# Tile 10 of adj loaded and used as the fourth, the projection of x behind the fifth tile

## The chip, the cores and the metric

The kernel runs on one core of one Trainium2 chip. The metric is device time in microseconds, from the first to the last instruction of one execution with what the runtime adds around it. Before the change the median of three runs is 238.44 us (238.04, 238.44, 240.01).

## The reference

adj is a 1354 x 1354 matrix of numbers from 0 to 1 with few nonzero entries away from the diagonal, x is 1354 x 64. With d the row sums of A, the reference computes

```python
S = A * dinv[:, None] * dinv[None, :]          # dinv = 1/sqrt(row sums)
P = I + t[0] * S + t[1] * S @ S                # t = sigmoid(theta)
S = P * d2inv[:, None] * d2inv[None, :]        # dinv again, of P's row sums
S = S * (rank of each entry in its row < 4)    # four largest of each row stay
out = layernorm(x + (S @ x) @ W.T + b)
```

Nearly all of the arithmetic is the square S @ S. It must be exact enough to pick the right four entries of each row.

## The kernel before, in words

**Tiles.** The 1354 rows are 11 tiles (T = 11) of 128 partitions, the last, tile 10, of 74 rows. `A` holds adj in fp32. Each tile divided by its row sums is split into two fp16 parts, `RH` (hi) and `RL` (lo: what the fp16 rounding left). `RT` holds their transposes in 22 blocks of 128 columns: ten of hi, then twelve of lo with the last 74 columns of hi and lo mixed in, so that the last, short block is not mostly empty (columns N to NL of `RL`, written by three small GpSimd copies for each tile, L241 to L243, semaphore `mixed_ready`).

**Products.** For an output tile i, `products(place, i, m, k)` (L554) adds the part of the sum that comes from tile k: three terms for k < 10 (hi x hi, lo x hi and hi x lo), two for k = 10. Each term has one stationary block of `RT` and 1354 moving columns in three matmuls of 512, 512 and 330. For k = 10 both terms use mixed blocks, and the moving rows of tile 10 have to stand twice in its 128 partitions: two DMAs (L211, L212) copy 54 rows of `RH` under tile 10's rows and 20 rows into `RL`; both report on `dup_landed`. A product with k = 10 waits for it.

**Stages.** Output tiles 0 and 1 are computed together while adj still arrives: TensorE takes k = 0, 1, 2, ... in turn (L583 to L607), k = 10 last, and transposes tiles 0 and 1 itself into PSUM (`tp`, L544), from which VectorE copies them to `RT` (L392). Tiles 2 to 10 are transposed by DMA from SP's queue (L183, L185). Then TensorE computes i = 2 to 9 with all eleven k, then tile 10 in five column pieces. There are two accumulators (`acc`, place 0 and 1): for tile i, product i - 2 must have been taken out by ScalarE (`take_product`, L304), which in turn waits for one of three `prod` slots, hence for the pick of i - 3 (`picked`).

**Preparing a tile.** ScalarE sums it (L260), VectorE takes the reciprocal (L367), the hi part is made by ScalarE (L268), or by VectorE for tiles 0, 2, 5 and 8 (L373), and the lo part by VectorE (L379, semaphore `lo_ready`). These follow each other on their engines in the order in which they are written.

**Column scales.** VectorE forms sums over all of `A` twice (L410). Each needs a row vector that SP first stores to DRAM and then sends to every partition (`to_every_partition`, L187; tensors `row_a`, `row_b`). The first pick of four entries needs the third such vector. The order on SP's queue is the order in which its function is written; DMA_TRANSPOSEs stand among these transfers.

**Projection.** y = x W.T is computed by TensorE from `xt_sb` and `wt_sb` (L571), written to DRAM by ScalarE's queue and gathered by row at the end.

Of the kernel before, what the change touches and what calls it, by code (L numbers as in the profile page):

```python
# [6 lines left out]
def build_poly_top4_gnn(nc, x, x_t, adj, theta, w_t, b, out):  # L7
# [32 lines left out]
    FILLS = [(0, 0, 8, 0), (0, 8, 16, 0), (1, 0, 8, 2), (1, 8, 16, 2), (0, 16, BH + BL, 3), (1, 16, BH + BL, 4)]  # L40
# [6 lines left out]
    WARM_UP = 12  # L47
    Y_CUTS = (5, 8)
# [3 lines left out]
    with ctx:  # L52
# [51 lines left out]
        y_acc = acc[:, 1, 0:T * C]  # L104
# [22 lines left out]
        tp_ready = sem("tp_ready")  # L127
        tp_copied = sem("tp_copied")
# [31 lines left out]
        def hi_of(t):  # L160

            if t in HI_BY_VECTOR:
                return hi_own, HI_BY_VECTOR.index(t) + 1
            return hi_ready, len([u for u in range(t + 1) if u not in HI_BY_VECTOR])

        @block.sync
        def _(sp):
            for t in range(T):
                sp.dma_start(A[0:rows(t), t, :], adj[t * P:t * P + rows(t), :]).then_inc(adj_landed[t], 16)
                if t == 0:  # L170
                    sp.dma_start(xt_sb, x_t[:, :]).then_inc(small_landed, 16)
                    sp.dma_start(wt_sb, w_t[:, :]).then_inc(small_landed, 16)
# [3 lines left out]
            def transpose_by_dma(i):  # L176

                n = P if i < T - 1 else PITCH - (T - 1) * P
                sp.wait_ge(lo_ready, i + 1)
                sp.wait_ge(mixed_ready, i + 1)  # L180
# [28 lines left out]
            sp.wait_ge(lo_ready, T)  # L209
            sp.wait_ge(mixed_ready, T)  # L210
            sp.dma_start(RH[LAST:P, T - 1, :], RH[0:K1, T - 1, :]).then_inc(dup_landed, 16)  # L211
            sp.dma_start(RL[LAST:K2, T - 1, 0:N], RH[K1:LAST, T - 1, :]).then_inc(dup_landed, 16)  # L212
            transpose_by_dma(6)
            transposed(range(5, 7))
            to_every_partition(1, row_b)
            for i in range(7, T):
                transpose_by_dma(i)
            transposed(range(7, T))
# [11 lines left out]
        def _(pool):  # L230
# [25 lines left out]
        def _(act):  # L256
# [6 lines left out]
            def hi_part(t):  # L263
                if t in HI_BY_VECTOR:
                    return
                m = rows(t)
                act.wait_ge(rd_ready, t + 1)
                nc.scalar.activation(RH[0:m, t, :], A[0:m, t, :], ACT.Copy,  # L268
                                     scale=rdS[0:m, t:t + 1]).then_inc(hi_ready, 1)
# [4 lines left out]
            row_sum(1)  # L274
            hi_part(1)

            for t in range(2, T):
                row_sum(t)
                if t == 3:

                    act.wait_ge(y_ready, T)
                    nc.scalar.activation(y_sb[:, 0:(T - 1) * C], y_acc[:, 0:(T - 1) * C], ACT.Copy).then_inc(y_copied, 1)
                    nc.scalar.activation(y_sb[0:LAST, (T - 1) * C:T * C], y_acc[0:LAST, (T - 1) * C:T * C],
                                         ACT.Copy).then_inc(y_copied, 1)
                if t > 2:
                    hi_part(t - 1)
# [4 lines left out]
            hi_part(T - 1)  # L291
# [6 lines left out]
            act.wait_ge(y_copied, 2)  # L298
# [46 lines left out]
        def _(dve):  # L345
# [18 lines left out]
            def reciprocal_sum(t):  # L364
                m = rows(t)
                dve.wait_ge(sums_ready, t + 1)
                nc.vector.reciprocal(rdS[0:m, t:t + 1], dS[0:m, t:t + 1]).then_inc(rd_ready, 1)  # L367

            def lo_part(t):
                m = rows(t)  # L370
                if t in HI_BY_VECTOR:
                    dve.wait_ge(rd_ready, t + 1)
                    nc.vector.tensor_scalar(RH[0:m, t, :], A[0:m, t, :], rdS[0:m, t:t + 1], None,  # L373
                                            ALU.mult).then_inc(hi_own, 1)

                if 1 < t < T - 1:
                    reciprocal_sum(t + 1)
# [4 lines left out]
                if t <= 1:  # L382
                    reciprocal_sum(t + 1)

            reciprocal_sum(0)
            for t in range(T):
                lo_part(t)

                for f, (i, b0, b1, after) in enumerate(FILLS):
                    if t == after:  # L390
                        dve.wait_ge(tp_ready, f + 1)
                        nc.vector.tensor_copy(RT[:, b0:b1, i * P:(i + 1) * P],  # L392
                                              tp[:, f % 2, 0:(b1 - b0) * P].rearrange("p (b c) -> p b c", c=P)
                                              ).then_inc(tp_copied, 1)
                if t == T - 2:
# [141 lines left out]
        def _(pe):  # L537
            pe.wait_ge(ident_ready, 1)

            with pe.Fori(0, WARM_UP):  # L540
                for _ in range(4):
                    nc.tensor.matmul(acc[:, 1, 0:P], ident[:, :], ident[:, :], start=True, stop=True)  # L542

            def transpose_blocks(f):  # L544

                t, b0, b1, _ = FILLS[f]
                if f >= 2:
                    pe.wait_ge(tp_copied, f - 1)
# [5 lines left out]
            def products(place, i, m, k, chunks=CHUNKS):  # L554

                if k < T - 1:
                    terms = [(P, k, RH), (P, k, RL), (P, BH + k, RH)]
                else:
                    terms = [(P, BH + BL - 2, RH), (K2, BH + BL - 1, RL)]
                for n, (rows_k, block_k, moving) in enumerate(terms):  # L560
                    for a, z_ in chunks:
                        last = nc.tensor.matmul(acc[0:m, place, a:z_], RT[0:rows_k, block_k, bass.ds(i * P, m)],  # L562
                                                moving[0:rows_k, k, a:z_],
                                                start=k == 0 and n == 0, stop=k == T - 1 and n == len(terms) - 1)
                return last

            def project(tiles):

                for t in tiles:
                    m = rows(t)  # L570
                    nc.tensor.matmul(y_acc[0:m, t * C:(t + 1) * C], xt_sb[:, t * P:t * P + m], wt_sb,  # L571
                                     start=True, stop=True).then_inc(y_ready, 1)

            pe.wait_ge(small_landed, 32)
            project(range(Y_CUTS[0]))
            pe.wait_ge(*hi_of(0))
            transpose_blocks(0)
            project(range(*Y_CUTS))
            pe.wait_ge(lo_ready, 1)
            transpose_blocks(1)  # L580
            project(range(Y_CUTS[1], T))

            pe.wait_ge(tp_copied, 2)  # L583
            products(0, 0, P, 0)
            pe.wait_ge(lo_ready, 2)
            transpose_blocks(2)
            transpose_blocks(3)
            products(0, 0, P, 1)
            pe.wait_ge(lo_ready, 3)
            products(0, 0, P, 2)  # L590
            pe.wait_ge(tp_copied, 4)
            pe.wait_ge(y_copied, 2)
            for k in range(3):
                products(1, 1, P, k)
            pe.wait_ge(mixed_ready, 2)
            transpose_blocks(4)
            transpose_blocks(5)
            for k in range(3, T):
                pe.wait_ge(lo_ready, k + 1)
                if k == 6:  # L600
                    pe.wait_ge(tp_copied, len(FILLS))
                if k == T - 1:
                    pe.wait_ge(dup_landed, 32)
                last0 = products(0, 0, P, k)
                last1 = products(1, 1, P, k)
            last0.then_inc(acc_ready, 1)
            last1.then_inc(acc_ready, 1)  # L607

            with pe.Fori(2, T - 2, 2) as i:
                for h in range(2):  # L610
                    pe.wait_ge(prod_ready, i + (h - 1))
                    pe.wait_ge(rt_ready, i + (h - 1))
                    for k in range(T):
# [3 lines left out]
            for c, (g, a, z_) in enumerate(LAST_CHUNKS):  # L617

                pe.wait_ge(prod_ready, T - 2 + g if c < len(LAST_CHUNKS) - 1 else T + 1)
                for k in range(T):  # L620
# [25 lines left out]
```

## Time and profile before

| | |
|---|---|
| Median of three runs | 238.44 us |
| Span of the profiled execution | 237.8 us |
| TensorE busy | 217.9 us, 92% |
| VectorE busy | 159.5 us, 67% |
| ScalarE busy | 49.0 us, 21% |
| GpSimd busy | 74.0 us, 31% |
| adj, 10 tiles of 677 KB | 9.9 us from issue to landing (median) |

The profile is of one execution, whose own time is given by its span from the first to the last instruction; it is 0.6 us below the median. A line of a timeline begins with the start and the length in us. The bracket at its end says how long the engine had been idle, and what released it. SPq rows are DMAs that SP issues: their length is what issuing took, not the transfer. Where TensorE is busy without a gap its work sets the time; where another engine idles, that costs nothing unless somebody waits for it.

### The profile page before, as it was taken

Reading aid. Unit: us, or ns where it says so; the run is one execution under the profiler, and the core shown is the slowest. Engines: PE = TensorE matmul, PEld = TensorE weight load, DVE = VectorE, ACT = ScalarE, POOL = GpSimd, SP = SyncE. Lnnn points to the kernel's source line nnn. Section 1 sums busy time; section 2 is a strip of 40 time slices with the busy share of each in tenths; the row PEclk is TensorE's granted clock in tenths of the full one; section 3 lists DMA queues with packets and bytes.
Section 4 is the critical chain, followed back from the end, with each engine's and each line's share of the span. In section 5 each row is a group of like instructions: output and inputs, shape, how many; then the busy total and the mean of one; then the engine's idle time right before and its main releaser. Section 6 shows DMA issues by size and latency. Waiting matters only on the chain.

```text
span 237.8 us, 3364 instructions
## 1 busy us (share of the span) xinstructions
PE 217.9 (92%) x1234; PEld 119.4 (50%) x1234; DVE 159.5 (67%) x280; ACT 49.0 (21%) x62; POOL 74.0 (31%) x84
## 2 busy tenths in 40 slices
PE   7899999959999999999999999999999999999400
PEld 6755555524555555555555555555555555767300
DVE  0792687219962999289999999990680590499732
ACT  4598099304002000001200200200200200400000
POOL 4363098100000000007546646644033023014080
PEclk9769999997999999999999999999999999999965
DMA  7999199791008970510001001001000000001010
GB/s 205 393 416 265 61 187 199 126 233 39 0 5 200 211 145 0 137 39 16 17 17 22 18 19 23 17 19 21 0 11 17 0 11 19 0 6 30 0 18 7
DMA packets 33424, 18.82 MB, mean 79 GB/s; under 512 B 30873, under 2 KB 30881, under 8 KB 33413
## 3 DMA queue, kind: packets, MB, share of 16 engines
q1 hardware_dynamic: 30505, 16.94, 31.8%
q0 software_dynamic: 1536, 1.40, 3.0%
q10 hardware_dynamic: 1372, 0.35, 0.7%
q8 instruction: 5, 0.08, 0.3%
q14 instruction: 6, 0.05, 0.1%
HBM read 11.54 MB, written 0.71 MB: 52 GB/s over the span
## 4 chain that ended last, share of the span: by engine, by line
PE 72%; DVE 7%; DMA 6%; issue 5%; SPq 3%; ACT 2%; POOL 2%; POOLq 1%; DVEq 0%
PE acc L562 69%; DVE RL L379 3%; POOL row_b L251 2%; DMA prod<-wt_dram 2%; DMA RL<-RH 2%; PE acc L571 2%; SPq L185 1%; DMA row_b<-y_scratch,idx 1%; PE tp L551 1%; ACT RH L268 1%; SPq L192 1%; DVE RH L373 1%; DVE idx L464 1%; DVE prod L450 1%; POOLq L52 1%
## 5 line engine op out<-in xcount | busy, mean ns | idle before, releaser
L562 PE MATMUL acc<-RH,RT 128*128 128x512 f16 (+4 forms) x735 | 159.5, 347 | 2.4 <-DMA RL<-RH 2.4
L562 PEld LDWEIGHTS acc<-RH,RT 128*128 (+2 forms) x735 | 72.5, 101 | 65.8 <-issue 4.7
L562 PE MATMUL acc<-RL,RT 128*128 128x512 f16 (+7 forms) x385 | 96.2, 347 | 0.0
L251 POOL DMA_INDIRECT row_b<-y_scratch,idx x44 | 51.4, 1168 | 138.0 <-DVE idx L464 127.9
L562 PEld LDWEIGHTS acc<-RL,RT 128*128 (+4 forms) x385 | 38.5, 100 | 33.5 <-issue 1.3
L450 DVE SCALAR_TENSOR_TENSOR prod<-A,c,prod 128x1354 f32<-128x1354 f32 x10 | 16.1, 1613 | 26.7 <-ACT prod L311 26.7
L311 ACT ACTIVATE prod<-acc,t1s 128x1354 f32<-128x1354 f32 x10 | 13.9, 1386 | 95.6 <-PE acc L562 83.1
L410 DVE SCALAR_TENSOR_TENSOR row_b<-A,row_a 128x1354 bf16<-128x1354 f32 (+1 forms) x11 | 16.5, 1566 | 9.4 <-DMA row_a<-col_scratch 9.4
L457 DVE TENSOR_TENSOR prod<-prod,row_a 128x1354 f32<-128x1354 f32 (+4 forms) x15 | 17.9, 1192 | 5.7 <-DMA row_a<-col_scratch 5.2
L410 DVE SCALAR_TENSOR_TENSOR row_a<-A,row_b 128x1354 bf16<-128x1354 f32 (+1 forms) x11 | 16.5, 1565 | 6.8 <-DMA row_b<-col_scratch 6.8
L379 DVE SCALAR_TENSOR_TENSOR RL<-A,rdS,RH 128x1354 f16<-128x1354 f32 (+1 forms) x11 | 18.1, 1646 | 1.9 <-ACT RH L268 1.9
L464 DVE FIND_INDEX8 idx<-top,prod 128x8 uint32<-128x1354 f32 (+1 forms) x11 | 17.2, 1562 | 0.0
L477 DVE SCALAR_TENSOR_TENSOR row_b<-row_b,wgt 128x64 f32<-128x64 f32 (+1 forms) x44 | 12.5, 283 | 6.2 <-DMA row_b<-y_scratch,idx 5.1
L502 DVE MAX8 top<-prod 128x8 f32<-128x1354 f32 x10 | 15.7, 1572 | 0.3
L317 ACT ACTIVATE std<-mv,eps 128x1 f32<-128x1 f32 (+1 forms) x11 | 3.2, 292 | 60.4 <-DVE mv L487 60.4
L260 ACT ACTIVATE RH<-A 128x1354 f16<-128x1354 f32 (+1 forms) x11 | 14.5, 1321 | 4.8 <-DMA A<-adj_dram 4.8
L268 ACT ACTIVATE RH<-A,rdS 128x1354 f16<-128x1354 f32 (+1 forms) x7 | 9.9, 1416 | 7.0 <-DVE rdS L367 7.0
L241 POOL COPY RL<-RH 128x54 f16<-128x54 f16 (+1 forms) x11 | 3.9, 351 | 19.3 <-DVE RH L373 14.1
L242 POOL COPY RL<-RH 128x74 f16<-128x74 f16 (+1 forms) x11 | 9.4, 853 | 0.0
L392 DVE COPY RT<-tp 128x1024 f16<-128x1024 f16 (+1 forms) x6 | 3.8, 641 | 7.4 <-PE tp L551 7.4
L243 POOL COPY RL<-RH 128x20 f16<-128x20 f16 (+1 forms) x11 | 8.4, 759 | 0.0
L542 PE MATMUL acc<-ident 128*128 128x128 f16 x48 | 4.9, 295 | 1.6 <-POOL ident L233 1.6
(68 smaller groups left out, 65.2 us busy)
## 6 DMA issues: line engine op xcount, KB each, us to landing
A<-adj_dram SPq DMA_DIRECT2D x10, 677.0 KB, 9.9
row_a<-col_scratch SPq DMA_DIRECT2D x2, 677.0 KB, 5.1
row_b<-y_scratch,idx POOLq DMA_INDIRECT x44, 2.5
row_b<-col_scratch SPq DMA_DIRECT2D x1, 677.0 KB, 4.4
A<-adj_dram SPq DMA_DIRECT2D x1, 391.4 KB
prod<-xt_dram SPq DMA_DIRECT2D x1, 338.5 KB, 5.1
y_scratch<-prod ACTq DMA_DIRECT2D x1, 320.0 KB
row_b<-x_dram SPq DMA_DIRECT2D x1, 320.0 KB
```

Source lines behind the costliest of these rows:

```text
L251: pool.indirect_dma_start(z[0:m, i % 2, k, :], None, y_dram[:, :], bass.IndirectOffsetOnAxis(ap=idx[0:m, i % 2, k:k + 1], axis=0)).then_in ...
L260: nc.scalar.activation(RH[0:m, t, :], A[0:m, t, :], ACT.Copy, scale=1.0 / S, accum_out=dS[0:m, t:t + 1]).then_inc(sums_ready, 1)
L268: nc.scalar.activation(RH[0:m, t, :], A[0:m, t, :], ACT.Copy, scale=rdS[0:m, t:t + 1]).then_inc(hi_ready, 1)
L311: nc.scalar.activation(prod[0:m, s, :], acc[0:m, g, 0:N], ACT.Copy, scale=t1s[0:m, :]).then_inc(prod_ready, 1)
L379: nc.vector.scalar_tensor_tensor(out=RL[0:m, t, 0:N], in0=A[0:m, t, :], scalar=rdS[0:m, t:t + 1], in1=RH[0:m, t, :], op0=ALU.mult, op1=ALU ...
L410: nc.vector.scalar_tensor_tensor(out=halves[0:m, h, :], in0=A[0:m, t, :], scalar=1.0, in1=row[0:m, :], op0=ALU.mult, op1=ALU.mult, accum_o ...
L450: then(nc.vector.scalar_tensor_tensor(out=prod[:, s, :], in0=A[:, i, :], scalar=c0[:, i:i + 1], in1=prod[:, s, :], op0=ALU.mult, op1=ALU.add))
L457: then(nc.vector.tensor_tensor(prod[0:m, s, a:z_], prod[0:m, s, a:z_], row_a[0:m, a:z_], ALU.mult))
L464: nc.vector.max_index(idx[0:m, i % 2, :], top[0:m, :], prod[0:m, s, :]).then_inc(picked, 1)
L477: ins = nc.vector.scalar_tensor_tensor(out=o[0:m, s, :], in0=z[0:m, s, k, :], scalar=wgt[0:m, s, k:k + 1], in1=src, op0=ALU.mult, op1=ALU.add)
L502: then(nc.vector.max(top[0:P, :], prod[:, i % SLOTS, :]))
L562: last = nc.tensor.matmul(acc[0:m, place, a:z_], RT[0:rows_k, block_k, bass.ds(i * P, m)], moving[0:rows_k, k, a:z_], start=k == 0 and n = ...
```

## The change

Four things are done.

- SP loads the tiles in the order 0, 1, 2, 10, 3, ..., 9 (`ORDER`; `at[t]` is the place of tile t in it, from 1). xt and wt come behind all of adj. Sums, hi, lo and mixed columns follow that order.
- The two copies that double tile 10's rows are issued before all transposes by DMA; tile 10 is transposed between tiles 3 and 4, and tiles 6 to 9 before the second row vector.
- The 11 matmuls of the projection stand behind k = 4 and write to `tp`'s banks. y is taken by ScalarE after its last hi part, in three pieces.
- At the start, ScalarE copies the first eight transposed blocks. TensorE issues single terms for tiles 0 and 1 as their operands become ready. The identity matmuls ahead are 64 and not 48, in loops of eight, and eight more stand behind the first transposes.

```diff
+    ORDER = [0, 1, 2, T - 1] + list(range(3, T - 1))
+    at = {t: n + 1 for n, t in enumerate(ORDER)}
-    WARM_UP = 12
+    WARM_UP = 8
+    WARM_ON = 8
...
-        y_acc = acc[:, 1, 0:T * C]
+        y_acc = [tp[:, h, :].bitcast(fp32) for h in range(2)]
...
-            for t in range(T):
+            for t in ORDER:
                 sp.dma_start(A[0:rows(t), t, :], adj[t * P:t * P + rows(t), :]).then_inc(adj_landed[t], 16)
-                if t == 0:
-                    sp.dma_start(xt_sb, x_t[:, :]).then_inc(small_landed, 16)
-                    sp.dma_start(wt_sb, w_t[:, :]).then_inc(small_landed, 16)
+            sp.dma_start(xt_sb, x_t[:, :]).then_inc(small_landed, 16)
+            sp.dma_start(wt_sb, w_t[:, :]).then_inc(small_landed, 16)
...
-            for i in range(NT, 6):
+            sp.wait_ge(lo_ready, at[T - 1])
+            sp.wait_ge(mixed_ready, at[T - 1])
+            sp.dma_start(RH[LAST:P, T - 1, :], RH[0:K1, T - 1, :]).then_inc(dup_landed, 16)
+            sp.dma_start(RL[LAST:K2, T - 1, 0:N], RH[K1:LAST, T - 1, :]).then_inc(dup_landed, 16)
+            for i in (2, 3, T - 1, 4, 5):
                 transpose_by_dma(i)
             transposed(range(NT, 5))
             to_every_partition(0, row_a)
...
-            transpose_by_dma(6)
-            transposed(range(5, 7))
+            for i in range(6, T - 1):
+                transpose_by_dma(i)
+            transposed(range(5, T))
             to_every_partition(1, row_b)
...
+            act.wait_ge(tp_ready, 1)
+            nc.scalar.activation(RT[:, 0:8, 0:P], tp[:, 0, :].rearrange("p (b c) -> p b c", c=P),
+                                 ACT.Copy).then_inc(first_fill, 1)
             hi_part(1)
...
             reciprocal_sum(0)
-            for t in range(T):
+            own_hi(0)
+            lo_part(0)
+            reciprocal_sum(1)
+            fill(1)
+            lo_part(1)
+            fill(2)
+            reciprocal_sum(2)
+            own_hi(2)
+            fill(3)
+            lo_part(2)
+            for n in range(3, T):
+                t = ORDER[n]
+                if n == 3:
+                    reciprocal_sum(t)
+                if t in HI_BY_VECTOR:
+                    own_hi(t)
+                if n < T - 1:
+                    reciprocal_sum(ORDER[n + 1])
                 lo_part(t)
...
+            transpose_blocks(0)
+            for _ in range(WARM_ON):
+                idle_matmul()
+            pe.wait_ge(first_fill, 1)
+            product(0, 0, P, 0, 0)
+            pe.wait_ge(lo_ready, at[0])
+            product(0, 0, P, 0, 1)
...
-            for k in range(3, T):
-                pe.wait_ge(lo_ready, k + 1)
+            for k in (2, 3, T - 1, *range(4, T - 1)):
+                pe.wait_ge(*hi_of(k))
+                pe.wait_ge(lo_ready, at[k])
                 if k == T - 1:
+                    pe.wait_ge(tp_copied, len(FILLS) - 1)
                     pe.wait_ge(dup_landed, 32)
                 last0 = products(0, 0, P, k)
                 last1 = products(1, 1, P, k)
+                if k == 4:
+                    pe.wait_ge(small_landed, 32)
+                    for t in range(T):
+                        m, c = rows(t), t % YH * C
+                        nc.tensor.matmul(y_acc[t // YH][0:m, c:c + C], xt_sb[:, t * P:t * P + m], wt_sb,
+                                         start=True, stop=True).then_inc(y_ready, 1)
```

Where the queue of SP begins, the rows stood like this before (`A<-adj_dram` of 74 partitions is tile 10, `prod<-xt_dram` and `prod<-wt_dram` are xt and wt, `th` and `b_row` theta and b):

```order
L169 DMA A<-adj_dram 128x1354
L171 DMA prod<-xt_dram 64x1354
L172 DMA prod<-wt_dram 64x64
L169 DMA A<-adj_dram 128x1354 x9
L169 DMA A<-adj_dram 74x1354
L173 DMA th<-theta_dram 128x2
L174 DMA b_row<-b_dram 128x64
L183 DMA_TRANSPOSE RT<-RH 128x10x128
L185 DMA_TRANSPOSE RT<-RL 128x12x128
```

After the change, in the same place:

```order
L173 DMA A<-adj_dram 128x1354 x3
L173 DMA A<-adj_dram 74x1354
L173 DMA A<-adj_dram 128x1354 x7
L174 DMA prod<-xt_dram 64x1354
L175 DMA prod<-wt_dram 64x64
L176 DMA th<-theta_dram 128x2
L177 DMA b_row<-b_dram 128x64
L209 DMA RH<-RH 54x1354
L210 DMA RL<-RH 20x1354
L186 DMA_TRANSPOSE RT<-RH 128x10x128
L188 DMA_TRANSPOSE RT<-RL 128x12x128
```

Seven full tiles now stand behind the 74-row tile. The two copies, which before were issued behind `row_a<-col_scratch`, stand right behind b.

On TensorE, behind k = 3, the matmuls for output tiles 0 and 1 (the first row is the first of k = 10) now read:

```order
L586 MATMUL acc<-RH,RT 128x512 [waits tp_copied,dup_landed,lo_ready,hi_ready]
L586 MATMUL acc<-RH,RT 128x512
L586 MATMUL acc<-RH,RT 128x330
L586 MATMUL acc<-RL,RT 128x512 x2
L586 MATMUL acc<-RL,RT 128x330
L586 MATMUL acc<-RH,RT 128x512 x2
L586 MATMUL acc<-RH,RT 128x330
L586 MATMUL acc<-RL,RT 128x512 x2
L586 MATMUL acc<-RL,RT 128x330
L586 MATMUL acc<-RH,RT 128x512 [waits lo_ready,hi_ready]
```

The wait for `dup_landed` has moved from the last of the eleven k to the fifth, with six tiles and the projection queued behind it.

## Rows read from the trace of the kernel before

**Rows 1.** Page, busy us, share of the span, instructions.

```profile
PE 217.9 (92%) x1234; PEld 119.4 (50%) x1234; DVE 159.5 (67%) x280; ACT 49.0 (21%) x62; POOL 74.0 (31%) x84
```

**Rows 2.** Timeline of TensorE: start, length, what, idle before and releaser.

```profile
7.06 1.33 PE L571 MATMUL acc<-prod 64*128 64x64 f32 x10 [0.61 <-DMA prod<-wt_dram]
...
12.31 1.31 PE L562 MATMUL acc<-RH,RT 128*128 128x512 f16 x3
...
49.59 0.74 PE L562 MATMUL acc<-RH,RT 128*128 128x512 f16 x3
52.73 0.74 PE L562 MATMUL acc<-RH,RT 128*128 128x512 f16 x3 [2.40 <-DMA RL<-RH]
...
56.40 1.03 PE L562 MATMUL acc<-RH,RT 128*128 128x512 f16 x3
57.27 0.73 PE L562 MATMUL acc<-RL,RT 128*128 128x512 f16 x3
...
111.88 0.73 PE L562 MATMUL acc<-RH,RT 128*128 128x512 f16 x3
```

**Rows 3.** Busy by stretch: engines, then PEclk, DMA share, GB/s.

```profile
54.00:55.00 1.00, 1.00 (x5) 0.33 (x3) 1.00 (x1) 0.56 (x1) 0.00 (x0) 0.50 0.51 98
```

**Rows 4.** Busy by stretch, for its last two columns, DMA share and GB/s.

```profile
19.00:20.00 1.00, 1.00 (x7) 0.50 (x6) 0.39 (x1) 1.00 (x2) 0.45 (x1) 1.00 1.05 423
22.00:23.00 1.00, 1.00 (x7) 0.47 (x6) 0.00 (x0) 0.70 (x2) 0.00 (x0) 1.00 0.13 54
30.00:31.00 1.00, 1.00 (x7) 0.51 (x6) 1.00 (x1) 1.00 (x2) 1.00 (x1) 1.00 0.05 5
```

**Rows 5.** DMA issues, KB and us to landing; the first two of adj's line.

```profile
L169 SPq DMA_DIRECT2D A<-adj_dram x11: 329/432/586, 0.7 to 7.1; - x11
DMA to landing us min/median/max: 3.9/9.9/22.9
...
A<-adj_dram SPq DMA_DIRECT2D x1, 391.4 KB
b_row<-b_dram SPq DMA_DIRECT2D x1, 32.0 KB, 18.0
th<-theta_dram SPq DMA_DIRECT2D x1, 1.0 KB, 22.2
```

**Rows 6.** Timeline of SP's queue: start and length of issuing.

```profile
7.45 5.91 SPq L173 DMA_DIRECT2D th<-theta_dram  x1
13.40 1.40 SPq L174 DMA_DIRECT2D b_row<-b_dram  x1
...
31.51 1.37 SPq L183 DMA_TRANSPOSE RT<-RH  x1
...
43.53 2.17 SPq L192 DMA_DIRECT2D col_scratch<-col_t  x4
46.86 0.35 SPq L196 DMA_DIRECT2D row_a<-col_scratch  x1
47.32 0.87 SPq L211 DMA_DIRECT2D RH<-RH  x1
48.23 0.76 SPq L212 DMA_DIRECT2D RL<-RH  x1
```

**Rows 7.** Timeline of ScalarE and VectorE, and two groups of the page.

```profile
4.65 1.33 ACT L260 ACTIVATE RH<-A 128x1354 f16<-128x1354 f32 x1 [2.41 <-DMA A<-adj_dram]
8.42 1.33 ACT L260 ACTIVATE RH<-A 128x1354 f16<-128x1354 f32 x1 [2.34 <-DMA A<-adj_dram]
52.38 1.57 DVE L410 SCALAR_TENSOR_TENSOR row_b<-A,row_a 128x1354 bf16<-128x1354 f32 x1 [9.40 <-DMA row_a<-col_scratch]
106.72 1.39 ACT L311 ACTIVATE prod<-acc,t1s 128x1354 f32<-128x1354 f32 x1 [12.52 <-DVE idx L464]
...
L379 DVE SCALAR_TENSOR_TENSOR RL<-A,rdS,RH 128x1354 f16<-128x1354 f32 (+1 forms) x11 | 18.1, 1646 | 1.9 <-ACT RH L268 1.9
L268 ACT ACTIVATE RH<-A,rdS 128x1354 f16<-128x1354 f32 (+1 forms) x7 | 9.9, 1416 | 7.0 <-DVE rdS L367 7.0
```

More of the change, by code:

```diff
@@ L236, in _ @@
             pool.wait_ge(cleared, 1)
-            for t in range(T):
+            for t in ORDER:
                 m, c = rows(t), N - LAST
@@ L381, in lo_part, with fill @@
                                                ).then_inc(lo_ready, 1)
[L382 to L395 removed]
+            def fill(f):
+                i, b0, b1 = FILLS[f]
+                dve.wait_ge(tp_ready, f + 1)
+                nc.vector.tensor_copy(RT[:, b0:b1, i * P:(i + 1) * P],
+                                      tp[:, f % 2, 0:(b1 - b0) * P].rearrange("p (b c) -> p b c", c=P)
+                                      ).then_inc(tp_copied, 1)
+            reciprocal_sum(0)
+            own_hi(0)
[8 more added lines that the diff above has]
+            lo_part(2)
+            for n in range(3, T):
+                t = ORDER[n]
[5 more added lines that the diff above has]
+                    reciprocal_sum(ORDER[n + 1])
+                lo_part(t)
+                if n < 5:
+                    fill(n + 1)
+                if n == T - 2:
                     dve.wait_ge(D_ready, 1)
@@ L538, in _, with idle_matmul @@
             pe.wait_ge(ident_ready, 1)
+            def idle_matmul():
+                nc.tensor.matmul(acc[:, 1, 0:P], ident[:, :], ident[:, :], start=True, stop=True)
             with pe.Fori(0, WARM_UP):
-                for _ in range(4):
-                    nc.tensor.matmul(acc[:, 1, 0:P], ident[:, :], ident[:, :], start=True, stop=True)
+                for _ in range(8):
+                    idle_matmul()
             def transpose_blocks(f):
-                t, b0, b1, _ = FILLS[f]
-                if f >= 2:
-                    pe.wait_ge(tp_copied, f - 1)
+                t, b0, b1 = FILLS[f]
+                if f == 2:
+                    pe.wait_ge(first_fill, 1)
+                elif f > 2:
+                    pe.wait_ge(tp_copied, f - 2)
                 for j in range(b0, b1):
@@ L552, in transpose_blocks @@
                 last.then_inc(tp_ready, 1)
-            def products(place, i, m, k, chunks=CHUNKS):
[L556 to L564, printed above, removed]
-                return last
@@ L567, in project, with terms @@
[L567 to L575, printed above, removed]
+            def terms(k):
+                if k < T - 1:
+                    return [(P, k, RH), (P, k, RL), (P, BH + k, RH)]
+                return [(P, BH + BL - 2, RH), (K2, BH + BL - 1, RL)]
@@ new lines, in product @@
+            def product(place, i, m, k, n, chunks=CHUNKS):
+                rows_k, block_k, moving = terms(k)[n]
+                for a, z_ in chunks:
+                    last = nc.tensor.matmul(acc[0:m, place, a:z_], RT[0:rows_k, block_k, bass.ds(i * P, m)],
+                                            moving[0:rows_k, k, a:z_], start=k == 0 and n == 0,
+                                            stop=k == ORDER[-1] and n == len(terms(k)) - 1)
+                return last
+            def products(place, i, m, k, chunks=CHUNKS):
+                for n in range(len(terms(k))):
+                    last = product(place, i, m, k, n, chunks)
+                return last
@@ L592, in _ @@
[L592 to L595, printed above, removed]
+            for _ in range(WARM_ON):
+                idle_matmul()
+            pe.wait_ge(first_fill, 1)
+            product(0, 0, P, 0, 0)
+            pe.wait_ge(lo_ready, at[0])
+            product(0, 0, P, 0, 1)
+            transpose_blocks(1)
+            pe.wait_ge(*hi_of(1))
+            product(0, 0, P, 1, 0)
+            pe.wait_ge(tp_copied, 1)
@@ new lines, in _ @@
+            product(0, 0, P, 0, 2)
+            product(0, 0, P, 1, 2)
+            transpose_blocks(2)
+            pe.wait_ge(lo_ready, at[1])
+            product(0, 0, P, 1, 1)
+            transpose_blocks(3)
+            pe.wait_ge(tp_copied, 2)
+            for k in range(2):
+                product(1, 1, P, k, 0)
+                product(1, 1, P, k, 1)
+            pe.wait_ge(tp_copied, 3)
+            for k in range(2):
+                product(1, 1, P, k, 2)
+            pe.wait_ge(mixed_ready, at[1])
@@ L612, in _ @@
                     pe.wait_ge(rt_ready, i + (h - 1))
-                    for k in range(T):
+                    for k in ORDER:
                         last = products(h, i + h, P, k)
@@ L619, in _ @@
                 pe.wait_ge(prod_ready, T - 2 + g if c < len(LAST_CHUNKS) - 1 else T + 1)
-                for k in range(T):
+                for k in ORDER:
                     last = products(g, T - 1, LAST, k, [(a, z_)])
```

68 lines of the change are left out of this document (24 added, 44 removed).

## The prediction

> **What bounds the kernel now.** I read the busy table first: TensorE is busy for 92% of the span [rows 1], so every microsecond it stands still, or works at half clock, is one of the run unless it is given back. Next comes TensorE's timeline [rows 2]. The start is identity matmuls, then the projection of x from 7.06; the first product is issued at 12.31. From there to 50.3 TensorE never stops. It then waits 2.40 us for the second of the two copies that double the rows of tile 10 (`RL<-RH`), the last tile of this stage. At 54 us the granted clock is 0.50, the 1.2 GHz level, [rows 3] where before the wait the engine had worked at full clock.
>
> Prices from the same rows. I call a triple one stationary block against the 1354 columns (512, 512, 330). From 57.27, the second triple of i = 2, to 111.88, the first of i = 5, lie 31 + 32 + 32 = 95 triples: 54.61 us, 0.575 each. The four triples from 52.73 to 56.40 took 3.67 and not 2.30, and the next 0.87 and not 0.575: the half clock cost 1.37 + 0.30 = 1.67 us. So the stage for i = 0 and 1 ends at 56.40, and stands 56.70 against one that leaves at full clock.
>
> The third view is the DMA share [rows 4]. While full tiles of adj land it is about 1 (423 GB/s). At 22 us it is 0.13 with 54 GB/s: two of 16 DMA engines. That is tile 10, 391 KB: it was issued at 7.1 and landed 22.9 us later, at 30.0 [rows 5]. theta (1 KB, issued 7.45) landed at 29.65 and b (issued 13.40) at 31.4 [rows 5, 6]: small transfers did not pass it. A transfer that uses the two slow engines waits until they are through with what SP queued before.
>
> The Trainium skill's DMA: Bandwidth & Descriptors, section "Why a DMA increments its semaphore by 16 and not by 1", says that the number of engines is the largest up to 16 that divides the outer dimension, counted from the lowest; that gives 2 for 74 rows, 9 for 54 and 10 for 20. By that rule, the trace agrees for 74 rows (0.13 of 16); for 54 and 20 no row here shows it.
>
> **The change, part by part.**
>
> *Start.* xt and wt leave the place behind tile 0. The reads of tiles 0 and 1 begin 3.77 us apart [rows 7]; at 423 GB/s a tile of 693 KB needs 1.64, I take 1.67. So xt and wt hold the queue for 2.1 us, and tile 1 lands at about 6.3, tile 2 at 8.0. The projection no longer stands before the first product. The first product now waits for one copy into RT by ScalarE; it should start near 9.2 instead of 12.31. I credit this with nothing at the end, because TensorE comes to a gate later, which is set by DMA. The longer warm-up and the 8 idle matmuls lie under tile 0's load and cost nothing; without that cover it is 8 x 0.1 us.
>
> *Tile 10 comes fourth.* It takes 30.0 - 21.7 = 8.3 us on its two engines, where 21.7 is tile 1 at 8.4 and eight tiles more at 1.67; its 401 kB at 54 GB/s are 7.4, and the start and end of the transfer fill the rest. The other fourteen engines run on, but each later tile has a share on the two. So tile 10 lands at 16.3, tile 3 at 17.9, tile 9 at 27.9, xt and wt at 30.0. All of this is as much work on the two engines as before, so they are through with it at the same time.
>
> *ScalarE and VectorE.* Sum of tile 10 from 16.3, of tile 3 from 17.9 to 19.4. The hi part of tile 10 follows to 20.6 (1.42 us), its lo part on VectorE to 22.2 (1.65), the sum of tile 4 (1.3) and the hi part of tile 3 to 23.3, and lo of tile 3 to 24.9 [rows 7]. TensorE has 18 triples for tiles 0 to 2, 10.4 us from 9.2, and some 3.5 more for 28 transposes and the half clock of the start (an estimate; before, the first ones took about 1.1 each): it is done near 23, waits for lo of tile 3, then needs 6 x 0.575 = 3.45 for tile 3: it reaches tile 10 at **28.4**.
>
> *The gate.* Tile 10's products wait for `dup_landed`. The two copies are issued at about 23, after lo and mixed columns of tile 10. They stand on SP behind tiles 3 to 9, xt, wt, theta and b. The sum: 30.0 for xt and wt, 1.4 for the tail to b (31.4 against 30.0), 0.2 for the copies themselves, which before landed at 52.59 while row_a's 677 KB ahead of them landed at 52.38 [rows 2, 6, 7]. **The copies land at 31.6.** From below: 29.0, if xt and wt at the end cost only their bytes (0.36 MB at 423 GB/s, 0.9) and the tail nothing. From above: 33.5, if they need the full 5.3 us that they took from issue to landing before, counted from tile 9's 27.9 plus about 0.3 of theta and b. I take 31.6, since it is built of the rows of these same transfers.
>
> By the Trainium skill's DMA: Bandwidth & Descriptors, "Anatomy of one DMA", one such copy costs about 2.0 us and its bytes at 436 GB/s. Its estimate for the two is 2.5 us from issue, 26 us in this run, so no wait at all; no row shows a copy on an idle queue, and the row of theta speaks against it here.
>
> *From the gate on.* TensorE stands 3.2 us, longer than the 2.40 that brought the half clock before, so I put the same 1.67 on it. It starts 0.14 after landing. Four triples for tile 10 and 36 for tiles 4 to 9 are 40 x 0.575 = 23.0. The projection now stands on the path with nothing behind which to hide: its first ten matmul records took 1.33 us [rows 2], so 22 take 2.9 (at half clock more). The lo parts of tiles 4 to 9 follow at ScalarE's pace of a sum and a hi part, 2.7 us a tile, until about 41, each before TensorE comes. Sum: 31.6 + 0.14 + 23.0 + 2.9 + 1.67 = 59.3, against 56.7 before: **+2.6 us.** The bounds 29.0 and 33.5 make it 0.0 and +4.5.
>
> *Order of thirds, copy by ScalarE, y in the banks of tp.* Hidden in front of the gate. y is stored only after the projection, which ends near 42; take_product(0) needs it at about 57. With those 15 us gone it would be a wait of its own.
>
> *SP's queue.* Before row_a now stand ten transposes, not eight, and both copies. Six took 31.51 to 43.53, 2.0 each [rows 6]; tile 10's are 80 columns wide of 128: 2 x 2.0 x 0.63 = 2.5, and the copies 0.8 of DMA time: row_a comes **3.3 us later**, and with it both sums over A and the first pick. Who waits: ScalarE takes product 3 from 106.72 to 108.11 [rows 7], and TensorE starts i = 5 at 111.88. The slack was 3.77. After: 111.4 against 111.88 + 2.6. No wait.
>
> All later work is TensorE's and moves as a block. The profiled span is 237.8, 0.6 under the median of 238.44; 238.44 + 2.6 = **241.1**.
>
> **The rivals.**
>
> *A, forecast (chance 0.62).* The gate is late, 239 to 242.9, centre 241.1.
>
> *B, no change.* The copies are not held by the two engines and land by 28.4, 5.3 us after an issue at 23. Then TensorE runs on from 24.9: 46 x 0.575 + 2.9 = 29.4, to 54.3, 2.4 early. But i = 5 would start at 109.5, and product 3 is taken at 111.4: it waits 1.9, and 0.5 of the gain is left: 237.9. For it: the DMA engines are mostly idle then. Against it: theta and b at 29.65 and 31.4. Chance 0.18.
>
> *C, faster: the same, with SP's chain no later than 1.4 us.* The transposes would have to start that much sooner than in the profile before, since the large piece no longer stands last. It decides at 109.5 on ScalarE: if product 3 is out of PSUM by then, the 2.4 us stay, 236.0. Against it: two things must hold at once. Chance 0.08.
>
> *D, slower still.* The copies land at 33.5 or more, or TensorE falls to 1.2 GHz a second time. The projection's short matmuls are where this could happen: 1.67 us again. 242.9 to 244.6, chance 0.12.
>
> **How the numbers follow.** About 1% (2.4 us) is what a measurement of this kernel tells from none. Over it on the slow side lies 0.36 of A and all of D: 0.48. Within it: 0.26 of A and B: 0.44. Faster: C, 0.08. The range reaches from B's 237.8, which leaves C and some of B out (0.14), to 243.6, which leaves half of D: 237.8 to 243.6.
>
> **What would show it.** The DMA row must keep a stretch near 50 GB/s until about 28, though tile 10 is no longer last: full tiles then wait on the two engines while fourteen are done. ScalarE must read tile 10 near 16 and tile 3 near 18, both after a wait for A. TensorE's wait at tile 10 for `RL<-RH` should be 2 to 5 us, ending at 30 to 33, with 0.50 of clock behind it; its second wait, near 23, for lo of tile 3. row_a should land at 55 to 57, and nothing should stand before i = 5. The forecast is wrong if the copies land before TensorE comes to them, if the two-engine transfer does not hold the tiles behind it, or if a wait at i = 5 takes the place of the gate's.

## The result, and the profile after

The changed kernel takes 245.03 us (median of four runs, 244.93 to 245.32); the kernel before, run beside it, 239.22. The ratio is 1.027, with a 95% interval of 1.021 to 1.032: slower by 5.8 us. Forecast was 241.1. The spans of the two profiles, 243.3 and 237.8, differ by 5.5. Executions of one kernel differ, those of the kernel before by up to 2%, in part with the clock that TensorE was granted, and ratios and intervals, here and below, leave out the runs that came out slow.

TensorE is still the engine that bounds the kernel, but with 89% of the span against the 92% of [rows 1]. Its busy time is the same as before (217.1 against 217.9), so what was lost is standing time. From the page of the change, busy us and share:

```profile
PE 217.1 (89%) x1258; PEld 119.7 (49%) x1258; DVE 159.4 (66%) x279; ACT 50.3 (21%) x64; POOL 73.4 (30%) x84
```

TensorE's timeline of the change (start, length, what, in brackets the idle time ahead and what ended it) answers to [rows 2]:

```profile
9.49 0.74 PE L586 MATMUL acc<-RH,RT 128*128 128x512 f16 x3 [0.67 <-ACT RT L276]
...
21.65 0.74 PE L586 MATMUL acc<-RH,RT 128*128 128x512 f16 x3
29.81 1.29 PE L586 MATMUL acc<-RH,RT 128*128 128x512 f16 x3 [7.42 <-DVE RL L380]
30.89 1.34 PE L586 MATMUL acc<-RL,RT 128*128 128x512 f16 x3
...
36.49 0.74 PE L586 MATMUL acc<-RH,RT 128*128 128x512 f16 x3 [0.85 <-DMA RL<-RH]
...
42.32 2.58 PE L636 MATMUL tp<-prod 64*128 64x64 f32 x22
44.82 0.75 PE L586 MATMUL acc<-RH,RT 128*128 128x512 f16 x3
```

The start works: the first product is issued 2.8 us sooner. At 22.4 TensorE is done with tiles 0 to 2. It then stands 7.42 us for lo of tile 3, falls to half clock, and stands 0.85 us more for the copies of tile 10. From 36.49 on it never waits again.

Where the 7.42 us come from, ScalarE's timeline shows; it answers to [rows 7]:

```profile
6.21 1.33 ACT L260 ACTIVATE RH<-A 128x1354 f16<-128x1354 f32 x1 [0.35 <-DMA A<-adj_dram]
...
10.64 1.32 ACT L260 ACTIVATE RH<-A 128x1354 f16<-128x1354 f32 x1
...
21.11 1.33 ACT L260 ACTIVATE RH<-A 74x1354 f16<-74x1354 f32 x1 [9.05 <-DMA A<-adj_dram]
...
22.58 1.33 ACT L260 ACTIVATE RH<-A 128x1354 f16<-128x1354 f32 x1
```

Tile 10 is read at 21.11, after 9.05 us of waiting; tile 3, right behind it, does not wait. The stretches that answer to [rows 3, 4] (length, busy of five engines, then granted clock, DMA share, GB/s):

```profile
10.00:19.00 9.00, 8.79 (x73) 5.29 (x72) 6.05 (x7) 2.05 (x3) 1.11 (x6) 1.00 1.02 230
21.00:23.00 2.00, 1.39 (x8) 0.52 (x6) 0.16 (x1) 1.84 (x3) 0.00 (x0) 1.00 1.02 409
28.00:36.00 8.00, 5.83 (x18) 2.33 (x18) 7.47 (x9) 7.97 (x11) 7.13 (x9) 0.60 1.04 83
```

From 10 to 19 us all DMA engines together moved 230 GB/s, though their busy share is 1.02. The kernel before, in the same nine microseconds and with the same busy share, moved 416 (its 1.2 GHz level at the start is in the 0.66):

```profile
10.00:19.00 9.00, 9.00 (x52) 5.51 (x52) 8.11 (x12) 8.93 (x13) 5.28 (x9) 0.66 1.02 416
```

SP's queue and the landing of its small transfers (the number at the end of the last two is us to landing) answer to [rows 5, 6]:

```profile
17.73 2.44 SPq L177 DMA_DIRECT2D b_row<-b_dram  x1
27.36 0.87 SPq L209 DMA_DIRECT2D RH<-RH  x1
28.27 0.76 SPq L210 DMA_DIRECT2D RL<-RH  x1
...
55.90 0.35 SPq L199 DMA_DIRECT2D row_a<-col_scratch  x1
...
b_row<-b_dram SPq DMA_DIRECT2D x1, 32.0 KB, 18.2
prod<-wt_dram SPq DMA_DIRECT2D x1, 16.0 KB, 25.7
```

b landed at 17.73 + 18.2 = 35.9 and the copies, which end TensorE's wait, at about 36.4.

### The profile page after: what moved, and what is told of

Read it like the earlier page. It is cut to its first block, busy times and chain, and to the rows that moved or that the text cites. A ratio compares the mean times of both kernels' runs of the same rounds, so it can differ in the third digit from the quotient of the medians.

```text
span 243.3 us, 3411 instructions
## 1 busy us (share of the span) xinstructions
PE 217.1 (89%) x1258; PEld 119.7 (49%) x1258; DVE 159.4 (66%) x279; ACT 50.3 (21%) x64; POOL 73.4 (30%) x84
## 4 chain that ended last, share of the span: by engine, by line
PE 71%; DMA 13%; issue 5%; DVE 3%; POOL 3%; ACT 2%; SPq 1%; POOLq 1%; DVEq 0%
PE acc L586 70%; DMA A<-adj_dram 8%; DMA RL<-RH 3%; POOL row_b L251 2%; DMA row_b<-y_scratch,idx 1%; PE tp L636 1%; SPq L173 1%; DVE idx L482 1%; DVE prod L468 1%; POOLq L54 1%; DVE top L520 1%; DVE prod L475 1%; POOL RL L242 1%; ACT RH L260 1%; ACT prod L313 1%
## 5 line engine op out<-in xcount | busy, mean ns | idle before, releaser
L380 DVE SCALAR_TENSOR_TENSOR RL<-A,rdS,RH 128x1354 f16<-128x1354 f32 (+1 forms) x11 | 18.2, 1656 | 4.0 <-ACT RH L268 4.0
L242 POOL COPY RL<-RH 128x74 f16<-128x74 f16 (+1 forms) x11 | 12.1, 1098 | 0.0
L369 DVE RECIPROCAL rdS<-dS 128x1 f32<-128x1 f32 (+1 forms) x11 | 1.7, 154 | 11.0 <-ACT RH L260 11.0
L559 PE MATMUL acc<-ident 128*128 128x128 f16 x72 | 6.9, 284 | 1.6 <-POOL ident L233 1.6
L559 PEld LDWEIGHTS acc<-ident 128*128 128x128 f16 x72 | 6.7, 133 | 1.6 <-issue 1.6
```

## The experiments

Ratios are against the kernel before, run on the same chip; its medians there were 238.0 to 238.5. The runs are of three sessions on three chips, and the changed kernel was measured in none of them, so differences of a few tenths to its 245.03 us, or from one session to another, mean little. A number in brackets behind a time is the ratio with its 95% interval.

### Tile 10 on more than two engines

```diff
-                sp.dma_start(A[0:rows(t), t, :], adj[t * P:t * P + rows(t), :]).then_inc(adj_landed[t], 16)
+                pieces = [(0, P)] if t < T - 1 else [(0, 64), (64, LAST)]
+                for r0, r1 in pieces:
+                    sp.dma_start(A[r0:r1, t, :], adj[t * P + r0:t * P + r1, :]).then_inc(adj_landed[t], 16)
...
-                act.wait_ge(adj_landed[t], 16)
+                act.wait_ge(adj_landed[t], 16 if t < T - 1 else 32)
```

In the changed kernel:

> The changed kernel with tile 10 loaded as 64 + 10 rows, so that more than two DMA engines carry it; nothing else differs. Theory 1 (the two-engine transfer is what costs: it held tile 3 and the two copies): tile 10 is read by ScalarE before 12 us, lo of tile 3 is done near 23.6 instead of 29.7, the copies land near 26 instead of 36.4, TensorE does not wait for them, the stage ends near 52.6, 4.1 us before the kernel before: about 235. Rival (the new order itself costs, by its long chain through ScalarE and VectorE, and the load only adds to it): lo of tile 3 stays later than 27 and the time stays over 239.

Measured: 235.11 us (0.989, 0.982 to 0.995). Nothing is left of the 5.8 us; the kernel is 3 us faster than the one before. Its TensorE waits:

```profile
9.40 0.74 PE L588 MATMUL acc<-RH,RT 128*128 128x512 f16 x3 [0.67 <-ACT RT L278]
11.95 1.32 PE L588 MATMUL acc<-RH,RT 128*128 128x512 f16 x6 [0.21 <-DVE RT L389]
23.63 0.74 PE L588 MATMUL acc<-RH,RT 128*128 128x512 f16 x3 [1.33 <-DVE RL L382]
```

The wait for lo of tile 3 shrank from 7.42 to 1.33 us, the one for the copies is gone. So the loss hangs on the load of one tile on two engines. But the kernel before has that load too, and the next run shows what is left when both are rid of it.

In the kernel before, the same edit:

> The kernel before with tile 10 loaded as 64 + 10 rows. Theory 1: the transposes by DMA start near 23 instead of 31 us, row_a is sent some 3.5 us earlier, the two copies land at about 49 and TensorE, which comes at 50.3, neither waits 2.40 us nor falls to half clock: 4.1 us faster, about 235. Rival (SP's queue is held by lo of the tiles and not by the load): row_a goes out at 46.9 as before, no gain, 239.

Measured: 233.73 us (0.986, 0.977 to 0.995), and in a second run with more rounds, of which

> The kernel before with tile 10 as 64 + 10 rows, once more with more rounds: the best so far. Expected 233.7 as in the first run, 1.5 to 2.5% under the kernel before.

was expected, 233.39 us (0.984, 0.977 to 0.992; six runs from 232.95 to 237.71). This one edit beats both kernels, and it beats the changed kernel with the same edit by 1.4 us (235.11): of the 5.8 us, some 4.4 hang on the engines that carry tile 10, and the rest of the change costs 1.4. TensorE's timeline of the second run around its old wait, and SP's of the first:

```profile
11.13 0.74 PE L564 MATMUL acc<-RH,RT 128*128 128x512 f16 x3 [0.26 <-DVE RT L394]
50.49 0.74 PE L564 MATMUL acc<-RH,RT 128*128 128x512 f16 x3 [0.46 <-ACT prod L313]
```

```profile
41.79 0.35 SPq L198 DMA_DIRECT2D row_a<-col_scratch  x1
42.24 0.87 SPq L213 DMA_DIRECT2D RH<-RH  x1
```

Between 11.13 and 50.49 there is no wait any more: the 2.40 us of [rows 2] and the half clock behind them are gone. row_a goes out at 41.8, 5.1 us sooner than in [rows 6], since the transposes by DMA no longer stand behind a transfer on two engines: the first two are issued by 25.5 and not by 31.4. The gain is 5.9 us by the spans (231.9), 1.8 more than expected. In this profile the granted clock also stayed at 1.00 from 8 to 16 us, where the kernel before showed half clock: its first products took 1.1 us each and those here 0.57. That part is not the load's: four runs of the kernel before had a mean clock of 0.975 to 0.977 as well and took 235.69 to 237.54 us, against 232.95 to 233.75 for the seven runs of the split kernel at 0.972 to 0.978. Between such runs the split wins about 3 us, and not 4 to 6. Only the mean clock of those runs is known; that they differ at the start is argued from the two profiles.

### One engine instead of two

The changed kernel with the pieces (0, 37) and (37, 74).

> The changed kernel with tile 10 loaded as 37 + 37 rows. 37 has no divisor up to 16 but 1, so by the rule on engines in the Trainium skill (DMA: Bandwidth & Descriptors, the section on why a DMA increments its semaphore by 16) one engine carries all 401 kB. Theory (the slowest engine's load sets when tile 10 and all tiles behind it land): at 27 GB/s that is 14.8 us alone and more beside other tiles, tile 10 lands at 28 us or later, the copies after 43, 7 to 15 us slower than the changed kernel: 252 to 260. Rival (the loss comes from the order, not from the number of engines): within 1 us of the changed kernel.

Measured: 252.36 us (1.061, 1.053 to 1.068), in the range of the theory. ScalarE's read of tile 10, and a stretch after the other engines are done:

```profile
29.47 1.33 ACT L262 ACTIVATE RH<-A 74x1354 f16<-74x1354 f32 x1 [17.98 <-DMA A<-adj_dram]
```

```profile
28.00:37.00 9.00, 0.00 (x0) 0.00 (x0) 3.00 (x6) 7.29 (x9) 2.33 (x5) 0.50 0.08 29
```

Share 0.08 is little more than one engine of 16, at 29 GB/s. With tile 10 on one, on two and on up to sixteen engines, tile 10 is read at 29.5, at 21.1 and, without any wait for A, at 11.9 us, and the times are 252.4, 245.0 and 235.1. TensorE's wait for lo of tile 3 was 16.66 us here. Both splits are in two pieces and only the number of engines differs, so it is not the splitting that helps. The number of engines that carry this one tile, in this place of the queue, is the cause of most of the loss.

### The order of loading alone

The kernel before, with the loads issued in the order 0, 1, 2, 10, 3, ..., 9, and nothing else.

> The kernel before with nothing changed but the order of loading: tile 10 fourth, while it is still used last. Theory 1: tile 3 lands near 24 instead of about 12, TensorE waits for lo of tile 3 until about 28.5 (some 2.5 us and half clock), and the last wait for the copies stays or grows, 3 to 6 us slower than the kernel before. Rival (the load order is harmless, the cost is in the order of use): within 1 us of the kernel before.

Measured: 247.44 us (1.040, 1.033 to 1.048), 9.4 us slower and beyond the range I gave. The direction is the theory's, the size is not:

```profile
24.63 1.33 ACT L260 ACTIVATE RH<-A 128x1354 f16<-128x1354 f32 x1 [11.70 <-DMA A<-adj_dram]
```

```profile
19.61 0.74 PE L562 MATMUL acc<-RH,RT 128*128 128x512 f16 x3
27.84 1.31 PE L562 MATMUL acc<-RH,RT 128*128 128x512 f16 x3 [7.48 <-DVE RL L379]
```

Tile 3 came at 24.6, as expected. What I left out: before the change VectorE takes the reciprocal of tile 3 ahead of lo of tile 2 (the line `if 1 < t < T - 1` in `lo_part`). So the late tile 3 held back tile 2 as well: TensorE had issued 6 triples before the wait, and 12 more, 6.9 us of work that needs only tiles 0 to 2, stood behind it. The changed kernel issues all 18 before its wait. That this is why it loses less from the same loads is read from the two traces; no run tests it alone.

### xt and wt behind tile 0 again

> The changed kernel with xt and wt loaded behind tile 0 again. In the changed kernel all sixteen engines together moved only 230 GB/s from 10 to 19 us. Theory H1 (tile 10 beside full tiles slows all engines): the stretch at 230 stays, tile 10 lands near 23, and the copies land near 36 as before: time within 1 us of the changed kernel. Theory H2 (xt, which fills only 64 partitions, slows what is beside it): no such stretch, tile 10 lands at 18.4, the copies near 32, about 4 us faster than the changed kernel.

Measured: 246.11 us (1.036, 1.029 to 1.043), 1.1 us above the changed kernel. Tile 10 was read at 22.89. The stretch from 13 to 19 us shows 226 and 233 GB/s (its two halves), as in the changed kernel. H2 is refuted: it is not xt that slows the loads there.

### Tile 10 from ScalarE's queue

```diff
-            for t in ORDER:
+            for t in range(T - 1):
...
+            act.dma_start(A[0:LAST, T - 1, :], adj[(T - 1) * P:N, :]).then_inc(adj_landed[T - 1], 16)
```

> The changed kernel with tile 10 (74 rows, still on two engines) loaded from ScalarE's queue at the start, so that no full tile of SP's queue stands behind it. Theory 1a (order on a queue): the two engines share their time, so tiles 1 to 4 land at half pace, every 3.3 us, tile 10 near 18, and adj is complete near 30 and not 34.7; ScalarE's one long wait of 9 us is gone, and the copies land at about 31 to 33: 3 to 5 us faster than the changed kernel, 240 to 242. Theory 1b (tile 10 slows all sixteen engines whatever the queue): the stretch at 230 GB/s comes now from about 2 us on, tile 1 lands after 9 us, and the time is not better than 244.

Measured: 243.78 us (1.023, 1.018 to 1.029), 1.2 us under the changed kernel, between the two theories.

```profile
7.79 1.33 ACT L260 ACTIVATE RH<-A 128x1354 f16<-128x1354 f32 x1 [4.98 <-DMA A<-adj_dram]
12.43 1.33 ACT L260 ACTIVATE RH<-A 128x1354 f16<-128x1354 f32 x1 [3.21 <-DMA A<-adj_dram]
17.29 1.33 ACT L260 ACTIVATE RH<-A 128x1354 f16<-128x1354 f32 x1 [1.21 <-DMA A<-adj_dram]
21.23 1.33 ACT L260 ACTIVATE RH<-A 74x1354 f16<-74x1354 f32 x1 [2.52 <-DMA A<-adj_dram]
```

```profile
8.00:19.00 11.00, 5.36 (x34) 3.18 (x35) 3.77 (x6) 6.29 (x8) 2.47 (x6) 0.69 1.01 308
```

The single long wait became four shorter ones, and even tile 0 came 3.4 us late. TensorE stood 3.92 and 2.92 us at the start for it, and the copies landed at 35.8, not at 31 to 33. The two engines carry the same bytes from either queue; what the queue changed here is who waits. That the whole rate is low beside tile 10 (308 GB/s here, 230 in SP's queue) holds in both.

### Is it the copies or tile 3?

The changed kernel, in which output tiles 0 and 1 take k = 10 last (`for k in range(2, T)`), so that nothing stands behind the copies.

> The changed kernel, tile 10 still loaded and prepared fourth, but its products for output tiles 0 and 1 issued last, so that the copies have until about 55 us. In the profile of the change TensorE waited 7.42 us for lo of tile 3 and then 0.85 us for the copies. Theory as the trace now has it (the loss sits in the wait for tile 3, behind the slow load): 0.9 us faster than the changed kernel, 244. Theory of the forecast (the copies are the gate): more than 2.5 us faster, under 242.5.

Measured: 244.62 us (1.030, 1.023 to 1.037), 0.4 under the changed kernel. Its TensorE waited 7.46 us for tile 3, nothing for the copies, and 0.46 behind the stage. Of the 0.85 us for the copies, 0.46 came back as a wait for ScalarE. So the theory of the forecast (under 242.5) is refuted: taking the copies out of the way alone wins 0.4 us, because the wait for tile 3 holds TensorE nearly as long. Nor is the wait for tile 3 alone the loss: without it TensorE would have stood for the copies until 36.35. Both end late for one reason, the load of tile 10.

### What the rest of the change is worth

With the load split, the changed kernel is 1.4 us slower than the kernel before with the same split (235.11 against 233.73). Three runs take that apart.

Of the change, the place of the projection alone (between tiles 5 and 6), on the kernel before with the split:

> The kernel before with tile 10 as 64 + 10 rows, and of the change only the place of the projection: its 11 matmuls stand between tiles 5 and 6 and write the banks of tp, ScalarE takes y after its last hi part; xt and wt are loaded behind tile 0 as before. Theory: TensorE has no spare time there, so the 2.5 us are paid in full, and nothing is won at the start, where the first product waits for VectorE's copy: 236.2 against 233.7. Rival (at the start the projection kept the first product back): no slower than 234.5.

Measured: 237.83 us (0.998, 0.995 to 1.001), 4.1 us over its base. The 22 matmul records took 2.5 us on the path, as expected. The rest is the clock: TensorE stood 0.92, 1.05 and 1.61 us at the start, and its first products ran at half clock, 11.24 to 15.52 us for the work that took 11.38 to 14.27 in the split kernel. Whether the missing projection is the cause is not shown: all ten runs have a mean clock of 0.960 to 0.967, against 0.972 to 0.978 in seven of the ten of its base, but the kernel before, with the projection in place, fell to half clock there too.

```profile
11.24 0.77 PE L565 MATMUL acc<-RH,RT 128*128 128x512 f16 x3 [1.61 <-DVE RT L395]
11.82 1.31 PE L565 MATMUL acc<-RL,RT 128*128 128x512 f16 x3
```

In the changed kernel with the split, two reciprocals taken sooner:

```diff
             fill(3)
+            reciprocal_sum(T - 1)
+            reciprocal_sum(3)
             lo_part(2)
```

> The changed kernel with tile 10 as 64 + 10 rows, and VectorE takes the reciprocals of tiles 10 and 3 before lo of tile 2 and not after it. In the split run ScalarE waited 3.13 us for that reciprocal, and TensorE 1.33 us for lo of tile 3. Theory: both waits shrink, lo of tile 3 is done 1.5 to 2 us sooner, TensorE's wait goes: 1.3 us faster than the split run, 233.8. Rival (TensorE's wait comes from another chain): 235.1 as the split run.

Measured: 234.49 us (0.984, 0.979 to 0.989). TensorE no longer waits for lo of tile 3, as expected, but now 0.86 us for the copies: they were issued at 19.24 and 20.15 and landed at about 26.1, behind all of adj. Of 1.33 us, 0.6 is won; a wait took the place of the one removed. This is the gate of the forecast again, now without the two-engine load.

The projection at the start again, in front of the first product, on top of that:

> As the run with the early reciprocals, and the projection stands at the start again: xt and wt behind tile 0, the 11 matmuls between the first transposes and the first product (in place of the 8 idle ones), y in the second accumulator and taken by ScalarE after the sum of tile 3. Theory (the projection costs its 2.5 us behind tile 4, and next to nothing where TensorE waits for its first operand): first product at 10.9 instead of 9.4, 2.5 less behind it: 1 us faster than with the early reciprocals, 232.8, and below the kernel before with the split load (233.7). Rival (the first product's delay of 1.5 us and the earlier wait for y eat it up): no faster than 233.8.

Measured: 234.37 us (0.984, 0.978 to 0.990), no faster: the rival. The first product came at 10.85, and the granted clock was 0.50 from 12 to 15 us. With a longer warm-up (`WARM_UP = 10`) to close the 0.5 us gap:

> As the run with the projection in front of the first product, and 80 identity matmuls ahead of the first transposes instead of 64: in that run TensorE stood 0.5 us before the transposes and fell to the 1.2 GHz level from about 11.8 to 15.2 us. Theory (the gap let the clock fall): it stays at 2.4 GHz and the stage ends 1.7 us sooner, 232.7. Rival (the projection's matmuls let it fall, not the gap): half clock from 11 to 15 us as before, 234.4.

Measured: 234.06 us (0.985, 0.980 to 0.990). In the profile the clock stayed at 1.00 from 8 to 20 us, as the theory has it, but of the four runs with the gap two had a mean clock of 0.974 and 0.977 as well (0.972 to 0.978 in the six without it), so the gap does not decide by itself. And the 80 matmuls ended at 9.0 and kept back the transposes and with them the first product (11.90 for 10.85). 0.3 us are left of the 1.7 expected, within the spread of the runs.

So of the change, with its loss removed, nothing that was tried beats the kernel before with the split load.

## Why the prediction was wrong in size

**Right in direction and in mechanism.** Slower, by the two-engine load of tile 10 that holds what SP queued behind it; the runs on one, two and sixteen engines show this. The view that told it was the DMA share of 0.13 [rows 4] with theta's landing behind the load [rows 5].

**The step that failed: "It takes 30.0 - 21.7 = 8.3 us on its two engines".** That is what it took alone, as the last load. Fourth, with full tiles beside it, it took from tile 2's landing near 7.9 (an estimate: the read of tile 1 at 6.21, and 1.67 for a tile) to 21.1, 13.2 us: the term is 4.9 us too small. "As much work on the two engines as before, so they are through with it at the same time" was the assumption, and it fell: wt landed at 9.83 + 25.7 = 35.5, not at 30.0. The two rows I had were both of one kind of traffic at a time, full tiles or tile 10, and none of the mixture.

**What hangs on it shifted with it.** Tile 10 read at 21.1 for 16.3 (+4.8); lo of tile 3 done at 29.7 for 24.9 (+4.8); the copies at 36.4 for 31.6 (+4.8), 0.4 to 0.5 us behind b, where I had taken 0.2. For the copies the equal number is in part luck: wt was 5.5 us late, and from wt to b it took 0.4 us and not the 1.4 of my sum. row_a was in use at 60.48 against 52.38 in [rows 7], +8.1 for 3.3; the difference is 4.8 again.

**The wait at the gate.** Forecast was 3.2 us; it was 0.85, since TensorE came to it at 35.6 and not at 28.4. 4.9 of these 7.2 us are the late tile 3, and 2.4 the half clock behind the long wait: six triples took 29.81 to 35.64, 5.83 us for 3.45. That half clock cost nothing in the end, because the copies landed later still. Keeping k = 10 for last won only 0.4 us.

**The half clock behind the gate**, 1.67 us in my sum, did not come. Most of the standing was one tile earlier, and TensorE was back at 2.4 GHz when it passed the gate: the triples from 36.49 are 0.58 apart.

**The projection**: 2.5 us between its neighbours for 2.9. A projection in the open did not bring the clock down.

**The sum, with measured terms:** 36.35 + 0.14 + 23.0 + 2.5 + 0 = 62.0 against 56.7: +5.3, and the spans say +5.5. Of my errors the late copies are +4.8, the half clock that did not come -1.67 and the projection -0.4, together +2.7. The forecast missed by 2.7 and not by 4.8 because the other two errors took off a part of the first, and that is luck. With the load as I had it and the other terms as measured, the sum would give +0.5; whether the half clock would then have come is open.

**SP's queue and i = 5.** The slack held, as forecast: product 3 was out at 114.0 + 1.4 = 115.4, TensorE came to i = 5 at about 117.3, and no wait is listed there. But of the 3.77 us of slack 1.9 were left, where my numbers said 3.1.

**The start** was hidden as forecast, 9.49 for 9.2.

**The rivals.** B and C, with the copies not held, are excluded: 36.4 is far from 28.4. D was the nearest: its copies land "at 33.5 or more", and they did, 2.9 us later; its time ends at 244.6, 0.4 short of the measured one. Its second way, a fall to 1.2 GHz at the projection, did not happen. The 2.5 us by the Trainium skill (DMA: Bandwidth & Descriptors, "Anatomy of one DMA"; the section gives its figures for DMAs that GpSimd issues, and these are SP's) for the two copies is not borne out by the trace here: they took 9.0 us from the first issue, behind the loads in the queue.

**The signs that I named.** Tile 10 was read at 21.1 and not near 16, and tile 3 behind it without a wait for A; the wait at the gate was 0.85 us and not 2 to 5, at full clock; row_a was in use at 60.5, where 55 to 57 was its landing by forecast; and no stretch near 50 GB/s stood before 27 us, but 230 from 10 to 19. Nothing stood before i = 5, as said.

The range ended at 243.6, and its upper bound was built on a late copy alone. I had no bound for the load of tile 10 itself beside other traffic, though the trace had a hint: from 4 to 7 us, with xt in the queue, the kernel before moved only 256 GB/s.

## What to carry to other kernels

Look for transfers with a small DMA share before moving them: the load of 74 rows ran on two engines, and loading 64 + 10 rows is a small edit that was worth 1.4 and 1.6% here (ratios 0.986 and 0.984), while the reordering around it won nothing. In this kernel the slow transfer was less harmful as the last of the loads (238.0) than as the fourth (247.4 with nothing else moved): its full time, and what it took from its neighbours, then stood ahead of seven tiles. And take a transfer's duration measured alone (8.3 us) as a lower bound for the same transfer among others (13.2 us).

## What the runs showed of the hardware

**Engines by rows.** 74 rows ran at 0.13 of 16 engines and 54 GB/s, 37 + 37 rows at 0.08 and 29 GB/s, 64 + 10 rows without such a stretch. By the rule in the Trainium skill, DMA: Bandwidth & Descriptors, "Why a DMA increments its semaphore by 16 and not by 1", that is two engines, one engine, and sixteen with ten. By that rule, the trace agrees for two and for one; for sixteen and ten the runs show only that the stretch is gone and that tile 10 is read at 11.9 us.

**A few-engine load slows the others, by more than its share.** Beside tile 10 on two engines all sixteen moved 230 GB/s (416 before), from ScalarE's queue 308, with tile 10 on one engine 303 from 13 to 25 us. The rate fell for a short time with a load of only 64 rows as well. With the tile as 64 + 10 rows in the changed kernel:

```profile
8.00:10.00 2.00, 1.33 (x18) 0.88 (x15) 0.80 (x2) 1.68 (x2) 1.13 (x3) 1.00 0.96 230
```

Why is open. Not shown apart are a limit where the rows are written (64 or 74 partitions and not 128), and engines that wait for one another through the queue; that xt stood among the loads was excluded by its run. It decides how large the mis-sized term is, not that it is there.

**The clock at the start.** It fell in some executions and not in others, and the length of one gap does not tell which. Without the projection at the start TensorE fell to the 1.2 GHz level after standing 0.92, 1.05 and 1.61 us, and in another kernel after 0.5 us before eight transposes and the projection; with that gap closed it stayed at 2.4 GHz. But the kernel before fell with a gap of 0.61 us ahead of its projection [rows 2], and the same start in the two profiles of its split load stayed at 2.4 GHz with gaps of 0.75 and 0.49 us. What decides it is open. In the changed kernel and in the one with the projection between tiles 5 and 6, the clock did not fall around the projection among dense products (1.00 from 42 to 46 and from 34 to 40 us).
